# Two transformer layers: the stages of a kernel put into one program with one order

### What is the reference?

```python
# x: (4, 1024, 128), 16 heads of 8, all float32
x = _layernorm(x + L0_attn(x))      # layer 0, first half
x = _layernorm(x + x @ weight.T + pooled(x) @ disha)
x = _layernorm(x + L1_attn(x))      # non-causal softmax attention
x = _layernorm(x + relu(x @ W1 + b1) @ W2 + b2)

def L0_attn(x):
    qkv = _ln(x, g_attn, b_attn) @ qkv_w + qkv_b         # 128 -> 384
    attn = causal_softmax_attention(qkv) @ out_w + out_b
    x = x + attn
    xs, vs = _ln(x, g1, b1), 0
    for _ in range(8):
        u = tanh(attn @ w_ctx + xs @ w_x + b_inl)
        vs = vs + 0.1 * (u - xs - vs)
        xs = xs + 0.1 * vs
    x = x + xs
    return x + gelu(_ln(x, g2, b2) @ ff_w1 + ff_b1) @ ff_w2 + ff_b2   # 128 -> 512 -> 128
```

### Which lines change?

All stages are now functions that emit one step of one batch (`Stage`), and one `Program` puts the steps of all stages in one list. Each engine goes through that list in a single block; there are no barriers, no hardware loops and no clearing of semaphores. Keys of the list keep the steps of a stage together. The first and the last stage work on batches of 1024 tokens in a wave, one step and two steps apart. The middle stage's steps and their order are as before. The weights for the middle stage are prepared by POOL early in the program. The work buffers of the middle two batches share SBUF with the ring `pT` of the attention, and the PSUM slots of the attention are handed out in the same list.

In the first stage the rest of q and of k is taken by DVE directly from PSUM; POOL took that of k before. In the last stage batches are turned without a copy by ACT ahead of it. The loads for the first groups of attention 1 were issued within the middle stage, behind the write of batch 0; now the entry `("load", 1)` stands behind the middle stage.

```diff
-        sem = stage_semaphores(nc, ctx, name, taken)
-        block = ctx.enter_context(nc.Block())
...
+    def load(sp, g):
+        layer, at = divmod(g, NGRP)
+        if at % NG == 0:
+            sp.wait_ge(handed.written[layer][at // NG], 32)
+        load_group(sp, scr[layer], slots, loaded[layer], at)
+
+    def sync(sp, entry):
+        if entry[0] == "load":
+            if entry[1] == 0:
+                sp.wait_ge(handed.ones_set, NG)
+            else:
+                sp.wait_ge(keyed, u.end[0])
+            for g in range(entry[1] * NGRP, entry[1] * NGRP + NG - 1):
+                load(sp, g)
...
+FIRST_STEPS = ["norm", "root", "scale", "turn", "q", "k", "v"]
...
+    def vector(dve, name, b):
+        def left(s):
+            dve.wait_ge(s_first[s], b + 1)
+            dve.scalar_tensor_tensor(out=rest[s][b], in0=bank[b], scalar=C(("bq0", "bk0")[s]), in1=parts[b][:, s, 0, :],
+                                     op0=ALU.add, op1=ALU.subtract).then_inc(s_rest[s], 1)
+
+        def third(s):
+            dve.wait_ge(s_second[s], b + 1)
+            dve.tensor_tensor(parts[b][:, s, 2, :], rest[s][b], parts[b][:, s, 1, :], ALU.subtract)\
+                .then_inc(s_parted[s], 1)
...
+        if name == "norm":
+            dve.wait_ge(x_in[b], 16)
+            ln.stats(dve, b, x[b])
...
+    def tensor(pe, name, b):
+        if name == "turn_attn":
+            pe.wait_ge(handed.normed, NPER + (b + 1) * NG * QH)
+            bank_free(pe, ("last", b))
+            turn_batch(pe, bank[b], attn[b], ident).then_inc(at_turned, 1)
...
+LAST_STEPS = (["turn_attn", "out", "norm5", "scale5", "turn5"] + [("up", j) for j in range(4)]
+              + [("down", i) for i in range(4)] + ["norm6", "scale6"])
...
+SHARED = (1, 2)
+RING = 3
+MID_AT = (0, 5, 10, 15)
+LAST_AT = (0, 2, 4, 6)
...
+    def __init__(self, units):
+        out = [(b + i, 0, -b, ("first", name, b)) for i, name in enumerate(FIRST_STEPS) for b in range(B)]
+        at = len(FIRST_STEPS) + B
+        out.append((at - 3.5, 1, 0, ("load", 0)))
+
+        attn = [units.order(layer) for layer in range(2)]
+        at -= attn[0][0][0]
+        out += [(at + tick, 1, n, entry) for n, (tick, entry) in enumerate(attn[0])]
+        end = at + units.end[0]
+
+        def batches(stage, steps, offsets, end):
+            for b, off in enumerate(offsets):
+                for i, name in enumerate(steps):
+                    s = off + i
+                    t = end + 10 + s
+                    out.append((t, 2, b, (stage, name, b)))
+            return end + 10
+
+        mid = batches("mid", MID_STEPS, MID_AT, end)
+        done = mid + MID_AT[-1] + len(MID_STEPS)
+        out.append((done + 0.5, 1, 0, ("load", 1)))
+        first_key = done + 1 - attn[1][0][0]
+        out += [(first_key + tick, 1, n, entry) for n, (tick, entry) in enumerate(attn[1])]
+        end = first_key + units.end[1] - units.end[0]
+        batches("last", LAST_STEPS, LAST_AT, end)
+        self.order = [x[-1] for x in sorted(out, key=lambda x: x[:3])]
...
+            @block.tensor
+            def _(pe):
+                pe.wait_ge(cut_out, 2)
+                pe.wait_ge(id_ready, 1)
+                for entry in program.order:
+                    if entry[0] in stages:
+                        stages[entry[0]].tensor(pe, *entry[1:])
+                    else:
+                        attn.tensor(pe, entry)
```

More of the change, by code:

```diff
@@ L2 @@
 from concourse import mybir
+from collections import namedtuple
 from contextlib import ExitStack
@@ L103, in key_units, with stage_semaphores @@
     return [(n, pairs) for n, (_, _, lo) in enumerate(steps) for pairs in pairs_by_width(CH - lo)]
[L106 to L120, removed]
+Stage = namedtuple("Stage", "sync gpsimd scalar vector tensor")
+def stage_semaphores(nc, ctx, prefix):
+    return lambda n: ctx.enter_context(nc.semaphore(f"{prefix}_{n}"))
 def load_group(sp, scr, slots, loaded, g):
@@ L132, in load_group @@
                     .then_inc(loaded[u], 16)
[L135 to L165, removed]
@@ L168, in attention @@
[L168 to L198, removed]
-        sem = stage_semaphores(nc, ctx, name, taken)
[L201 to L222, removed]
-        block = ctx.enter_context(nc.Block())
[L225 to L269, removed]
-            def mask(m):
-                g, n = divmod(m, NS)
-                lo = steps[n][2]
-                pool.wait_ge(exped, step_last[m] + 1)
@@ new lines, in slot_free @@
+    def slot_free(pe, entry):
+        if place.before[entry] is None:
+            return
+        kind, i = place.before[entry]
+        if kind == "max":
+            pe.wait_ge(reduced, i + 1)
+        elif kind == "key":
+            pe.wait_ge(exped, i + 1)
+        elif kind == "turn_max":
+            pe.wait_ge(max_copied, i + 1)
+        elif kind == "turn_out":
+            pe.wait_ge(normed, i + 1)
+        elif kind == "first":
+            pe.wait_ge(handed.v_made[0], i + 1)
+        elif kind == "mid":
+            pe.wait_ge(handed.v_made[1], i + 1)
+        else:
+            pe.wait_ge(handed.out_made, i + 1)
@@ new lines, in tensor @@
+    def tensor(pe, entry):
+        if entry[0] == "max":
+            g, qh, pairs, qt, part, at, w, causal = u.max_unit[entry[1]]
+            s = g % NG
+            if entry[1] == u.first_unit[g]:
+                pe.wait_ge(loaded[g // NGRP][s], LOADS * (g % NGRP // NG + 1))
+            if entry[1] == 0:
+                pe.wait_ge(halved, 8 * 16)
+            slot_free(pe, entry)
+            to = slot(entry)
+            for i, h2 in enumerate(pairs):
+                outs = [to[:, par, i * w:(i + 1) * w] for par in range(2)]
+                for par in range(2):
+                    r = ROWS * par
+                    last = pe.matmul(outs[par], Qs[s][r:r + MROW, h2, qt * P:(qt + 1) * P],
+                                     Ks[s][r:r + MROW, h2, at:at + w], start=True, stop=True)
+                if causal and at + w == (qt + 1) * P:
+                    for j in range(2):
@@ L696, in wave @@
-def wave(steps, lag):
-    order = [(i + lag * b, b, name) for i, name in enumerate(steps) for b in range(B)]
-    return [(name, b) for _, b, name in sorted(order)]
-class RowNorm:
-    def __init__(self, ctx, nc, taken, name, roots):
-        def sb(n, shape):
-            return ctx.enter_context(nc.sbuf_tensor(f"{name}_{n}", shape, F32))
-        sem = stage_semaphores(nc, ctx, name, taken)
-        self.eps, self.neg_half = roots
+                            last = pe.matmul(outs[par][:, w - P:w], id2[r:r + ROWS, j, :], mask2[r:r + ROWS, j, :],
+                                             start=False, stop=True, skip_group_check=True)
@@ new lines, in tensor @@
+            last.then_inc(scored, 1)
+        elif entry[0] == "key":
+            g, m, pairs = u.key_unit[entry[1]]
+            _, qh, kt, lo, _ = u.step[m]
+            s, w = g % NG, CH - lo
+            q = g * QH + qh
+            if m == u.first_step[q] and pairs[0] == 0:
+                pe.wait_ge(max_rows[q % 4], 32 * (q // 4 + 1))
+            slot_free(pe, entry)
+            to = slot(entry)
+            for i, h2 in enumerate(pairs):
+                for par in range(2):
+                    r = ROWS * par
+                    last = pe.matmul(to[:, par, i * w:(i + 1) * w], Ks[s][r:r + MROW + 3, h2, kt * P:(kt + 1) * P],
+                                     Qs[s][r:r + MROW + 3, h2, qh * CH + lo:(qh + 1) * CH], start=True, stop=True)
+            last.then_inc(keyed, 1)
+        elif entry[0] == "weigh":
+            _, m, piece, of = entry
+            g, qh, kt, lo, cut = u.step[m]
+            q = g * QH + qh
+            if piece == 0:
+                if cut:
+                    pe.wait_ge(masked, u.masks[m + 1])
+                else:
+                    pe.wait_ge(exped, u.step_last[m] + 1)
+                if m == u.first_step[g * QH]:
+                    pe.wait_ge(v_ready, g + 1)
+                if m == u.first_step[q]:
+                    if q % NPER < 2:
+                        pe.wait_ge(handed.v_made[g // NGRP], B)
+                    if q >= 2:
+                        pe.wait_ge(evacuated, q - 1)
+            wide = (CH - lo) // of
+            a = lo + piece * wide
+            for h in range(GH):
+                last = pe.matmul(pv_ps[q % 2][32 * h:32 * h + 32, a:a + wide], vs[g % 2][:, kt, h, :],
+                                 pT[m % PRING][:, h, a:a + wide], start=m == u.first_step[q] and piece == 0,
+                                 stop=True, skip_group_check=True)
+            if piece == of - 1:
+                last.then_inc(weighed, 1)
+        elif entry[0] == "turn_max":
+            q = entry[1]
+            slot_free(pe, entry)
+            pe.wait_ge(max_split, q + 1)
+            to = slot(entry)[0:3 * MCOLS, 0, 0:P // 2].bitcast(BF16)
+            pe.transpose(to, parts[q % 2].rearrange("p s c -> p (s c)"), ident_bf).then_inc(max_turned, 1)
+        elif entry[0] == "turn_out":
```

(220 more changed lines are left out.)

1273 lines of the change are left out of this document (521 added, 752 removed).

### What did one profiled run look like?

How to read it: one execution, slowest core, us unless ns; L and a number is a source line. 1 busy time by engine, 2 the same in 40 slices (tenths; PEclk the granted TensorE clock), 3 DMA queues, 4 the chain that set the end, 5 groups by cost and what they waited for, 6 DMA issues and landing times. The chain is left out here.

```text
span 1628.9 us, 32306 instructions
## 1 busy us (share of the span) xinstructions
PE 1392.8 (86%) x13008; PEld 577.2 (35%) x13008; DVE 1290.4 (79%) x1850; ACT 1063.1 (65%) x1196; POOL 281.5 (17%) x554
## 2 busy tenths in 40 slices
PE   3469999999999577888658999999999999999757
PEld 2223434344433233455512333333333323332445
DVE  3778888888885268877669999999999999994362
ACT  2617777777778255644216888888888888889322
POOL 1522313132322212222100000000000000000341
PEclk9759999999999689989857999999999999999888
DMA  3521111110100000002210000000000000000000
GB/s 108 137 91 30 30 36 34 31 43 23 43 4 3 1 0 1 0 1 87 89 39 21 22 22 22 22 22 22 22 22 22 22 22 22 2 3 3 1 26 26
DMA packets 42256, 47.86 MB, mean 29 GB/s; under 512 B 11264, under 2 KB 26496, under 8 KB 41984
## 3 DMA queue, kind: packets, MB, share of 16 engines
q1 hardware_dynamic: 41680, 45.32, 9.3%
q10 hardware_dynamic: 432, 0.53, 0.1%
HBM read 30.22 MB, written 15.47 MB: 28 GB/s over the span
## 5 line engine op out<-in xcount | busy, mean ns | idle before, releaser
L339 DVE TENSOR_REDUCE l_negp<-l_ps 128x2 f32<-128x1024 f32 (+2 forms) x832 | 952.2, 1181 | 74.0 <-PE l_ps L395 35.6
L309 ACT ACTIVATE l_pT<-l_ps 128x1024 f32<-128x1024 f32 (+1 forms) x832 | 819.8, 992 | 200.4 <-PE l_ps L411 171.3
L432 PE MATMUL l_ps<-l_pT,l_vs 128*32 128x256 f32 (+3 forms) x6640 | 512.2, 384 | 2.1 <-POOL l_pT L276 1.5
L389 PE MATMUL l_ps<-Ks,Qs 48*128 48x512 bf16 (+3 forms) x1792 | 334.8, 374 | 55.9 <-DVE l_negp L339 24.0
L411 PE MATMUL l_ps<-Qs,Ks 51*128 51x512 bf16 (+3 forms) x1792 | 319.4, 365 | 15.5 <-DVE l_negp L339 8.8
L432 PEld LDWEIGHTS l_ps<-l_pT,l_vs 128*32 128x32 f32 x6640 | 134.2, 108 | 167.7 <-issue 138.1
L411 PEld LDWEIGHTS l_ps<-Qs,Ks 51*128 51x128 bf16 x1792 | 81.0, 93 | 316.1 <-issue 148.5
L389 PEld LDWEIGHTS l_ps<-Ks,Qs 48*128 48x128 bf16 x1792 | 88.3, 94 | 215.7 <-ACT l_pT L309 91.4
L276 POOL TENSOR_SCALAR_AFFINE_SELECT l_pT<-l_pT 128x512 f32<-128x512 f32 x128 | 81.1, 635 | 302.5 <-ACT l_pT L309 302.4
L263 POOL CAST l_parts<-l_negm 128x16 bf16<-128x16 f32 x64 | 12.6, 196 | 430.6 <-DVE l_negm L344 427.4
L749 PE MATMUL m_ps<-m_three,wx 128*128 128x512 f32 x112 | 61.7, 687 | 16.8 <-DVE m_three L911 16.4
(11 more groups left out here) (130 smaller groups left out, 1166.5 us busy)
## 6 DMA issues: line engine op xcount, KB each, us to landing
Qs<-scr_q SPq DMA_DIRECT2D x128, 64.0 KB
Ks<-scr_k SPq DMA_DIRECT2D x64, 96.0 KB
Qs<-scr_q SPq DMA_DIRECT2D x128, 32.0 KB
Ks<-scr_k SPq DMA_DIRECT2D x64, 64.0 KB
scr_q<-a_part SPq DMA_DIRECT2D x8, 384.0 KB, 3.7
scr_k<-a_part SPq DMA_DIRECT2D x8, 384.0 KB, 3.9
scr_q<-m_three SPq DMA_DIRECT2D x4, 768.0 KB, 3.5
scr_k<-m_three SPq DMA_DIRECT2D x4, 768.0 KB, 4.3
```

The costliest lines, as they stand in the source:

```text
L309: act.activation(dst, src, ACT.Exp, scale=SCALE).then_inc(exped, 1)
L339: dve.tensor_reduce(dst, src, AX_X, ALU.max, negate=True).then_inc(reduced, 1)
L389: last = pe.matmul(outs[par], Qs[s][r:r + MROW, h2, qt * P:(qt + 1) * P], Ks[s][r:r + MROW, h2, at:at + w], start=True, stop=True)
L432: last = pe.matmul(pv_ps[q % 2][32 * h:32 * h + 32, a:a + wide], vs[g % 2][:, kt, h, :], pT[m % PRING][:, h, a:a + wide], start=n == first ...
```

### How long did it take before?

| | before |
|---|---|
| median of 3 runs | 1631.87 us (1630.77 to 1632.95) |
| the profiled execution | 1630.6 us, span 1628.9 us |
| granted TensorE clock, mean | 0.929 |
| PE / DVE / ACT / POOL busy | 86% / 79% / 65% / 17% |
| first stage, first to last work | 19.3 to 86 us |
| attention 0 | 89.2 to 538.3 us |
| middle stage | 543.8 to 833.2 us |
| attention 1 | 835.7 to 1511.2 us |
| last stage | 1511.7 us to the end |

### Did it help?

New time over old: 0.962, so faster.

| | before | after |
|---|---|---|
| median | 1632.14 us (1630.77 to 1632.95, 4 runs) | 1570.21 us (1568.54 to 1571.24, 4 runs) |
| span of the profiled execution | 1628.9 us | 1568.5 us |
| granted TensorE clock, mean | 0.929 | 0.941 |
| PE / DVE / ACT / POOL busy, us | 1392.8 / 1290.4 / 1063.1 / 281.5 | 1381.1 / 1284.6 / 1039.5 / 254.4 |

The ratio is 0.962, with a 95% interval of 0.9604 to 0.9637. The kernel is 61.9 us faster; the forecast was 48 us, and the lower end of its range (1571 to 1596 us) lies 0.8 us above the result.

What follows compares the result with a forecast made beforehand. Matrix and vector engines are nearly full in both attention stages, so gains lie around them: 35 (start) + 5 - 4 + 1 (seams) + 11 (last stage) = 48 us, 1631.9 to 1584 us; 8 in 10 between 1571 and 1596.

Steps and rivals of the forecast that it cites:

- The start: First stage: batch 0 starts at 6 us, about 43 us of vector work plus 6 us stalls, maxima at about 55 us; gain 35 us.
- The loads of the first group: First stage: their issue takes 6.6 us, comes after batch 0's write, and they should be in by about 50 us.
- The seam ahead of the middle stage: Before the middle stage: the matrix engine's wait of 5.5 us goes; gain 5 us.
- The loads ahead of the second attention: Before the second attention: loads behind the last batch's write move first scores from 835.7 to about 839.5 us; loss 4 us.
- The last stage: Last stage: one wave instead of two passes takes 107 us, not 118 us; gain 11 us.
- 80 us of matrix work: Last stage: one wave is bound by the same 80 us of matrix work as the two passes before.
- 15 us for one fill, gaps and slow clock: Last stage: added to the matrix work, one fill of about 10 us, some gaps and slow clock 5 us.
- 12 us for the tail: Last stage: one tail of norm and store, 12 us, added at the end.
- The other side: Attention: added waits or moved buffers cost 0.08 us more per each of 832 units, 67 us, about 1651 us; slower 0.02.

### Why was the prediction right in direction and too small?

**The measured outcome.** The kernel went from 1632.1 to 1570.2 us. In the traces 60.4 us are gained: 35.7 by the start (first maxima at 54.45 instead of 90.17 us), 20.8 by the last stage (116.4 to 95.7 us), 5.7, 3.3 and 2.1 by the seam ahead of the middle stage, by that stage itself and by the seam ahead of the last stage; 5.9 are lost by late loads ahead of the second attention and 1.2 in the first attention. The main cause is that the first stage starts when its first batch has landed (6.47 us instead of 19.55), and that the first and the last stage no longer fill and drain twice. Three runs show its parts. With the last stage put back into two passes of two batches the kernel took 1598.4 us, and the stage 121.9 us: 26.3 us lost, more than the stage had gained. With the first statistics held back until all of x, the weights and the masks had landed, the first maxima came 11.9 us later (1579.9 us). With the first stage in two passes they came 9.65 us later (1579.3 us). The rest of the start's gain is read from traces and was not tested: about 7 us of gap where the barrier behind the first stage stood, and 6 us within its passes.

The traces gained 12.4 us more than the forecast's 48. Of these 9.8 lie in the last stage, where the forecast's sum failed, and 3.3 in the middle stage, which it put at nothing; the other stretches nearly cancel.

**The start, forecast at 35 us: 35.7, with one step wrong.** The forecast said that batch 0 starts when its own data is in, at 6 us (6.47), that VectorE is the limit with 43 us of work (41.0 busy of 48 us), and that maxima begin at 55 us (54.45). The loads of the first group were forecast to be in by 50 us. Their issue ended at 50.4 us, but the landing behind it had been put at nothing and took until 53.6 us, and VectorE stood idle for 2.4 us ahead of its first maxima. That the total still fits is partly luck: the work was 2 us less than forecast.

**The seam ahead of the middle stage, forecast at 5 us: right, 5.7.** But the forecast took the barrier for its idle time alone. The middle stage, whose steps were not changed, got 3.3 us shorter by itself. TensorE's granted clock in its first steps was 1.00 (the 2.4 GHz level) where it had been idle for no time, and 0.59, mostly the 1.2 GHz level of 0.50, where a gap of 6.84 us was put in the barrier's place. With that gap the first turn took 1.94 us instead of 1.04 and 2.7 of the 3.3 us came back. The Trainium skill's page "TensorE: Matmul & The Clock Gate" says in "Why this matters for your kernels" that idle stretches between bursts of matmuls put the array back to its slow rate; the runs here agree, with 0.59 against 1.00.

**The loads ahead of the second attention, forecast as a loss of 4 us: the mechanism was right, the size too small, 5.9.** The forecast added 6.6 us of issue and 2 us of landing to the last write and came to first scores 3.8 us late. In fact the issue of the first group's 14 loads took 7.2 us (787.55 to 794.77), and the load of the keys ended TensorE's wait only at 798.25 us, 3.5 us after the last of these issues and 11.2 us after the last write was issued. It also compared with the old seam only. Against a program without barrier the late loads cost 9.2 us: with them issued behind the middle stage's first batch, as before, the kernel took 1560.9 us, and 1.1 us lay between the last values and the first maxima instead of 10.3. In the Trainium skill, the page "DMA: Bandwidth & Descriptors", "Rules for kernel authors", asks for early issue and a late wait; here that is 9.2 us at this seam.

**The last stage, forecast at 11 us: this is the step that failed, 20.8.** The forecast kept "80 us of matrix work" as a fixed sum and then added 15 us for one fill, gaps and slow clock, and 12 us for the tail. Three terms were off:

- The matrix work is 73.0 us, not 80. The 80.4 us had been read at a granted clock of 0.83 over the stage, so they held slow matmuls already; in the single wave the clock is 0.96, and 1.00 in TensorE's last 64 us. The slow clock was thus counted twice, once in the 80 and once in the 15. With the last stage in two passes the same matmuls took 78.8 us at 0.87.
- Fill and gaps are 8.9 us and not 15: from the first turn (1472.85) to TensorE's end (1554.82) are 82.0 us, less 73.0 busy. The other batches' turns and projections fill part of the first norm, and the longest wait left is 5.7 us. Before the change TensorE was idle for 25.7 us in this stage.
- The tail is 13.7 us and not 12.

80 - 73.0 = 7.0 and 15 - 8.9 = 6.1, less 1.7 for the tail, are 11.4 us, the distance from the forecast's 107 to 95.7 us. The barrier was a small part of this: 2.1 us at the seam.

**The other side did not come.** The forecast named added waits and moved buffers in 832 units of attention as the way to a slower kernel. The second attention took 674.45 us before and 674.44 after, so they cost nothing there. The first took 1.2 us longer, and the traces point to the clock and not to the program, though no run tested it: in a stretch of 4.5 us near its start the granted clock was 0.50 where it had been 1.00, and in three runs of edited kernels with a clock of 1.00 there it took 448.3 us, against 448.5 before the change.

### What carries over to other kernels?

Where a stage takes its batches in passes with a barrier, price the passes by what the bounding engine does between them (here 5.7 us of work in 21), and take that engine's work at full clock: the idle time is charged once, and the slow matmuls behind it go with it (a gap of 6.84 us was followed by a granted clock of 0.59 here). When barriers go, look for what they hid: a load that stood early in the old order and late in the new one cost 9.2 us once nothing else was waited for. Compare two traces by marks that exist in both; it shows at once that an unchanged stage moved by 3.3 us.

### What did the runs show of the hardware that was not expected?

Scalings on DVE took twice as long beside an addition of POOL. In the last stage of the kernel after, three groups of eight scalings of 128x128 took 4.15 to 4.17 us where POOL's addition ran at the same time, and the five others 2.13 to 2.14 us:

```profile
1482.72 2.34 POOL L932 TENSOR_TENSOR x_tm<-x_tm,r_sb 128x1024 f32<-128x1024 f32 x1
1482.79 4.15 DVE L509 TENSOR_SCALAR own<-x_tm,n_mv,n_rs 128x128 f32<-128x128 f32 x8 [2.04 <-POOL n_rs L503]
...
1511.87 2.14 DVE L509 TENSOR_SCALAR own<-x_tm,n_mv,n_rs 128x128 f32<-128x128 f32 x8 [2.05 <-POOL n_rs L503]
```

The first of these lies in the stage's fill, where PE waits for it. The kernel before has the same there: four scalings took 3.98 us at 1526.72 us beside POOL's additions, where groups of four without such an addition took 1.08 to 1.12 us. Not all work of DVE is slowed: the statistics at 1488.10 us took 1.65 us beside POOL's next addition, as they do without. No run moved POOL's addition, so what it is worth stays open.

The time of attention 0 changed between executions although its steps did not. From the first maxima to DVE's last product it took 448.3 to 448.5 us in four traces (the kernel before, the start held back, the early loads, the gap ahead of the middle stage) and 449.5 to 450.1 us in three (the kernel after, and the two runs with a stage in two passes). The granted clock separates the same two groups: in the 4.5 us that begin 31.5 us behind the first maxima it was 1.00 in the four and 0.50 in the three. The kernels before and after:

```profile
121.70:126.20 4.50, 3.46 (x55) 1.55 (x49) 3.14 (x3) 2.86 (x5) 1.22 (x2) 1.00 0.28 87
...
86.00:90.50 4.50, 4.23 (x43) 1.75 (x41) 2.71 (x3) 2.79 (x4) 1.22 (x2) 0.50 0.27 80
```

In these stretches PE got through 55 matmuls and through 43. So the clock's rise to its full level came later by some microseconds in three of the seven traces. No run set the moment of this rise, so what decides it stays open.
